# A DLRM tower on one core: cross products as nine shifted runs, and one small table moved from lookup to gather

## The diff under test

The cross products of a half tile were one VectorE instruction over 16 steps x 9 x 9 elements, with both operands broadcast. They become nine instructions, one for each turn: run `turn` multiplies fields A(turn), A(turn+1), ... (wrapping round) by the nine B fields, 16 x 9 elements. So that the wrap is a plain run, `raw` gets nine more columns ahead of its fields, filled by one more copy for each tile with a second copy of group A. The weights that meet the cross products have to stand in the same new order: ScalarE lays them out once, with 17 copies of diagonal runs and two for the folded part, which the first weight transposes and the load of the small tables wait for. The table of field 25 leaves the lookup and is gathered from every tile on, so that a tile from 2 on has 21 gathers in place of 20, and one lookup phase of 40 matmuls, 8 one-hot instructions and one sum in place of two phases with 50, 18 and two.

```diff
-ROWS8, ROWS10 = 1000, 1250
-TABLES8, TABLES10 = (9, 12, 16, 17, 23), (25,)
-ORDER = tuple(f for f in range(FIELDS) if f not in TABLES8 + TABLES10) + TABLES8 + TABLES10
-N8, N10 = len(TABLES8), len(TABLES10)
-NSMALL = N8 + N10
+SMALL_ROWS = 1000
+SMALL_TABLES = (9, 12, 16, 17, 23)
+ORDER = tuple(f for f in range(FIELDS) if f not in SMALL_TABLES) + SMALL_TABLES
+NSMALL = len(SMALL_TABLES)
 LARGE = FIELDS - NSMALL
-PER8, PER10 = 8, 10
-SMALL_PARTS = ROWS8 // PER8
-assert SMALL_PARTS * PER10 == ROWS10
-SMALL_BLOCKS8, SMALL_BLOCKS10 = N8 * PER8, N10 * PER10
-SMALL_CHUNKS = SMALL_BLOCKS8 + SMALL_BLOCKS10
+PER_PART = 8
+SMALL_PARTS = SMALL_ROWS // PER_PART
+SMALL_CHUNKS = NSMALL * PER_PART
...
-        raw = sb("raw", [P, STEPS, FIELDS])
+        raw = sb("raw", [P, STEPS, NA + FIELDS])
...
-        w1_rows = sb("w1_rows", [P, FIELDS * FIELDS])
+        w1_room = sb("w1_room", [P, (NC + 1) * CROSS])
+        w1_rows = w1_room[:, 0:FIELDS * FIELDS]
+
+        cross_sums = w1_room[:, :].rearrange("p (c a b) -> p c a b", a=NA, b=NB_)
...
+            sp.wait_ge(cross_laid, CROSS_COPIES + FOLDED)
+            sp.dma_start(small_rows[:, :].rearrange("p (f r) -> p f r", f=NSMALL),
+                         rows_small.rearrange("f (p a) k -> p f (a k)", a=PER_PART)).then_inc(small_rows_loaded, 16)
...
-                by_c = wide2[:, 0:NC, 0:CROSS].rearrange("p c (a b) -> p c a b", b=NB_)
                 rows_a = sums[:, :, 0:ROW_B].rearrange("p j (l m) -> p j l m", m=FIELDS)
                 rows_b = sums[:, :, ROW_B:ROW_C].rearrange("p j (l m) -> p j l m", m=WID_B)
                 for c in range(NC):
                     step(nc.vector.tensor_tensor(
-                        by_c[:, c], rows_a[:, C0 + c, :, B0:C0],
+                        cross_sums[:, c], rows_a[:, C0 + c, :, B0:C0],
                         rows_a[:, B0:C0, :, C0 + c].rearrange("p b a -> p a b"), ALU.add))
...
-                        by_c[:, c], by_c[:, c], rows_b[:, 0:NA, :, NB_ + c], ALU.add))
+                        cross_sums[:, c], cross_sums[:, c], rows_b[:, 0:NA, :, NB_ + c], ALU.add))
                 settle()
-
-                for n in range(FOLDED):
-                    step(nc.vector.tensor_copy(
-                        wide2[:, SHARES * n:SHARES * (n + 1), SECOND:FULL],
-                        wide2[:, UNFOLDED + n, 0:CROSS].rearrange("p (x r) -> p x r", r=FOLD)))
-                settle()
+                dve.sem_inc(cross_summed, 1)
...
-                for a in range(PER8):
-                    if a == 0:
-
-                        wait_for(dve, look_done, through(i, q, 2, 2 * more - 1))
+
+                wait_for(dve, look_done, through(i, q, 1, more))
+                for a in range(PER_PART):
                     nc.vector.tensor_scalar(
-                        onehot8[:, a].rearrange("p f n -> p (f n)"), ids_half[buf][:, 0:N8 * P],
+                        onehot[:, a].rearrange("p f n -> p (f n)"), ids_half[buf],
                         row_of[0:SMALL_PARTS, a:a + 1], None, ALU.is_equal).then_inc(onehot_ready, 1)
-                for a in range(PER10):
-                    if a == 0:
-
-                        wait_for(dve, look_done, through(i, q, 2, 2 * more))
-                    nc.vector.tensor_scalar(
-                        onehot10[:, a].rearrange("p f n -> p (f n)"), ids_half[buf][:, N8 * P:NSMALL * P],
-                        row_of[0:SMALL_PARTS, PER8 + a:PER8 + a + 1], None, ALU.is_equal).then_inc(onehot_ready, 1)
-
-            def add_parts(i, q, more, buf, group):
-
-                f, num = ((LARGE, N8), (LARGE + N8, N10))[group]
-                dve.wait_ge(look_done, through(i, q, 2, 2 * more + group + 1))
+
+            def add_parts(i, q, more, buf):
+
+                dve.wait_ge(look_done, through(i, q, 1, more + 1))
                 nc.vector.tensor_reduce(
-                    rows[buf][:, EMB * f:EMB * (f + num)].rearrange("p (f k) -> p f k", k=EMB),
-                    acc_look[:, 0:num * SPLITS * EMB].rearrange("p (f s k) -> p f k s", s=SPLITS, k=EMB),
+                    rows[buf][:, EMB * LARGE:EMB * FIELDS].rearrange("p (f k) -> p f k", k=EMB),
+                    acc_look[:, 0:NSMALL * SPLITS * EMB].rearrange("p (f s k) -> p f k s", s=SPLITS, k=EMB),
                     mybir.AxisListType.X, ALU.add).then_inc(look_added, 1)
...
-                    dve.wait_ge(look_added, through(i, q, 2, -2))
+                    dve.wait_ge(look_added, through(i, q, 1, -1))
 
                 wait_for(dve, half_ready, i * (HALVES * HALF_STEPS) + 2 * q * HALF_STEPS)
-                nc.vector.transpose(raw[:, :, :].rearrange("p t f -> p f t"),
+                nc.vector.transpose(raw[:, :, NA:NA + FIELDS].rearrange("p t f -> p f t"),
                                     rows[q % 2][:, :].rearrange("p (f t) -> p f t", t=EMB)
                                     ).then_inc(raw_ready, 1)
-                dve.wait_ge(raw_ready, i * TILES_PER_BLOCK + (q + 1))
+                dve.wait_ge(raw_ready, i * (2 * TILES_PER_BLOCK) + (2 * q + 1))
                 dve.sem_inc(rows_free, 1)
+
+                nc.vector.tensor_copy(raw[:, :, 0:NA], raw[:, :, NA:2 * NA]).then_inc(raw_ready, 1)
+                dve.wait_ge(raw_ready, i * (2 * TILES_PER_BLOCK) + (2 * q + 2))
                 if look:
-                    add_parts(i, q, -1, (q + 1) % 2, 0)
+                    add_parts(i, q, -1, (q + 1) % 2)
                 for h in range(2):
-                    if look and h == 1:
-                        add_parts(i, q, -1, (q + 1) % 2, 1)
-                    x = raw[:, HALF * h:HALF * (h + 1), :]
+                    steps_of = slice(HALF * h, HALF * (h + 1))
+                    x = raw[:, steps_of, NA:NA + FIELDS]
...
-                    nc.vector.tensor_tensor(
-                        dst[:, :, FIRST:FIRST + CROSS].rearrange("p t (a b) -> p t a b", b=NB_),
-                        x[:, :, A0:B0].unsqueeze(3).broadcast_to([P, HALF, NA, NB_]),
-                        x[:, :, B0:C0].unsqueeze(2).broadcast_to([P, HALF, NA, NB_]),
-                        ALU.mult).then_inc(half_ready, 1)
+                    for turn in range(NB_):
+                        nc.vector.tensor_tensor(
+                            dst[:, :, FIRST + NB_ * turn:FIRST + NB_ * (turn + 1)],
+                            raw[:, steps_of, turn:turn + NA], x[:, :, B0:C0], ALU.mult).then_inc(half_ready, 1)
...
-            def look_up(i, q, more, group):
-
-                onehot, num, per, first = ((onehot8, N8, PER8, 0), (onehot10, N10, PER10, SMALL_BLOCKS8))[group]
-                pe.wait_ge(onehot_ready, through(i, q, ONEHOTS, more * ONEHOTS + (PER8 if group == 0 else ONEHOTS)))
-
-                wait_for(pe, look_added, through(i, q, 2, 2 * more + group))
-                for f in range(num):
+            def look_up(i, q, more):
+
+                pe.wait_ge(onehot_ready, through(i, q, PER_PART, (more + 1) * PER_PART))
+
+                wait_for(pe, look_added, through(i, q, 1, more))
+                for f in range(NSMALL):
                     at = SPLITS * EMB * f
-                    for a in range(per):
+                    for a in range(PER_PART):
                         ins = nc.tensor.matmul(
                             acc_look[:, at:at + SPLITS * EMB], onehot[:, a, f, :],
-                            small_parts[:, first + per * f + a].rearrange("p s k -> p (s k)"),
-                            start=(a == 0), stop=(a == per - 1))
+                            small_parts[:, PER_PART * f + a].rearrange("p s k -> p (s k)"),
+                            start=(a == 0), stop=(a == PER_PART - 1))
...
+                pe.wait_ge(cross_laid, CROSS_COPIES + FOLDED)
...
-                    if isinstance(i, int) and i == 0 and n < 2:
-                        look_up(0, 0, 0, n)
-                    if look and n in (LOOK8_AFTER, LOOK10_AFTER):
-                        look_up(i, q, 0, int(n == LOOK10_AFTER))
+                    if isinstance(i, int) and i == 0 and n == 0:
+                        look_up(0, 0, 0)
+                    if look and n == LOOK_AFTER:
+                        look_up(i, q, 0)
...
+            def lay_cross():
+
+                act.wait_ge(cross_summed, 1)
+                for turn in range(NB_):
+                    for b0, num, a0 in ((0, NB_ - turn, turn), (NB_ - turn, turn, 0)):
+                        if num:
+                            first = a0 * NB_ + b0
+                            nc.scalar.copy(
+                                wide2[:, 0:NC + 1, NB_ * turn + b0:NB_ * turn + b0 + num],
+                                cross_sums.rearrange("p c a b -> p c (a b)")[
+                                    :, :, first:first + (NB_ + 1) * (num - 1) + 1:NB_ + 1]).then_inc(cross_laid, 1)
+                act.wait_ge(cross_laid, CROSS_COPIES)
+                for n in range(FOLDED):
+                    nc.scalar.copy(
+                        wide2[:, SHARES * n:SHARES * (n + 1), SECOND:FULL],
```

(41 more changed lines are left out.)

## The computation

```python
# 2048 samples, 26 fields, embeddings of 32 elements
e = jnp.stack([tbl_f[ids[:, f]] for f in range(26)], axis=1)
...
def _cin_layer(x_prev, x0, W, b):
    return jnp.einsum('bik,bjk,hij->bhk', x_prev, x0, W) + b[None, :, None]
x1 = _cin_layer(inputs, inputs, W1, b1)
x2 = _cin_layer(x1, inputs, W2, b2)
z = jnp.sum(jnp.concatenate([x1, x2], axis=1), axis=-1)
...
h = jnp.concatenate([z, dense_ctx], axis=1)
h = jnp.maximum(h @ W_top1 + b_top1, 0.0)
h = jnp.maximum(h @ W_top2 + b_top2, 0.0)
y = h @ W_top3
```

## Where the time went without the edit

| | before |
|---|---|
| median of 3 runs | 542.03 us (541.34 to 544.45) |
| profiled execution, its own time | 542.52 us |
| its span | 540.8 us |
| busy: TensorE matmul / VectorE / ScalarE / GpSimd | 482.0 / 367.7 / 179.9 / 363.3 us |
| indirect gathers (GpSimd) | 332, with 1092 ns busy each |
| TensorE clock granted, mean | 0.962 of full |

### Profiler output for the unedited kernel

How to read it: one execution, slowest core, us unless ns; L and a number is a source line. 1 busy time by engine, 2 the same in 40 slices (tenths; PEclk the granted TensorE clock), 3 DMA queues, 4 the chain that set the end, 5 groups by cost and what they waited for, 6 DMA issues and landing times.

```text
span 540.8 us, 12359 instructions
## 1 busy us (share of the span) xinstructions
PE 482.0 (89%) x4643; PEld 459.5 (85%) x4643; DVE 367.7 (68%) x1175; ACT 179.9 (33%) x515; POOL 363.3 (67%) x340
## 2 busy tenths in 40 slices
PE   3945555399999999999999999999999999999997
PEld 3525554399999999999999999999999999999996
DVE  5019999878686877869596858686868686748200
ACT  3742632133332424241424242424233332423332
POOL 6777877877777777777777777787778777500000
PEclk9986979599999999999999999999999999999999
DMA  7210015201212120202111121212121212000000
GB/s 211 67 15 12 11 23 129 49 15 20 47 19 47 18 50 12 53 11 42 21 30 33 21 42 20 44 19 44 20 45 18 45 17 49 11 10 5 9 5 3
DMA packets 25032, 18.39 MB, mean 34 GB/s; under 512 B 11024, under 2 KB 22604, under 8 KB 24879
## 3 DMA queue, kind: packets, MB, share of 16 engines
q0 software_dynamic: 10624, 5.46, 9.5%
q1 hardware_dynamic: 14382, 12.61, 7.5%
HBM read 15.48 MB, written 0.01 MB: 29 GB/s over the span
## 4 chain that ended last, share of the span: by engine, by line
PE 47%; SPq 24%; DVE 12%; DMA 6%; issue 5%; POOL 4%; ACT 1%; DVEq 0%
PE acc_first L720 16%; SPq L350 13%; PE acc_second L724 11%; SPq L347 11%; PE acc_look L658 6%; DMA trip<-trip 5%; POOL rows L378 4%; PE acc_mlp L790 3%; PE acc_mlp L799 3%; PE acc_mlp L791 3%; DVE late L466 2%; DVE diag L605 2%; DVE pairs L608 2%; PE acc_z L767 1%; PE acc_z L739 1%
## 5 line engine op out<-in xcount | busy, mean ns | idle before, releaser
L378 POOL DMA_INDIRECT rows<-in_tbl,ids_all x332 | 362.4, 1092 | 104.5 <-issue 102.5
L720 PE MATMUL acc_first<-diag,pairs 128*127 128x108 f32 x1024 | 205.2, 282 | 14.0 <-DVE pairs L615 14.0
L724 PE MATMUL acc_second<-diag,pairs 128*99 128x96 f32 x1024 | 171.8, 250 | 0.0
L720 PEld LDWEIGHTS acc_first<-diag,pairs 128*127 128x127 f32 x1024 | 155.7, 192 | 18.8 <-DVE pairs L615 14.9
L724 PEld LDWEIGHTS acc_second<-diag,pairs 128*99 128x99 f32 x1024 | 134.0, 168 | 0.0
L903 ACT COPY trip<-acc_first 127x432 f32<-127x432 f32 x128 | 66.5, 519 | 157.5 <-PE acc_second L724 157.3
L605 DVE COPY diag<-raw 32x416 f32<-32x416 f32 x128 | 71.5, 559 | 55.0 <-PE acc_second L724 51.7
L739 PE MATMUL acc_z<-trip,weights 127*128 127x128 f32 x832 | 97.1, 277 | 1.0 <-ACT weights L869 1.0
L739 PEld LDWEIGHTS acc_z<-trip,weights 127*128 127x128 f32 x832 | 94.1, 192 | 2.1 <-ACT weights L869 1.2
L608 DVE TENSOR_TENSOR pairs<-raw 128x288 f32<-128x288 f32 (+8 forms) x288 | 71.2, 317 | 0.0
L658 PE MATMUL acc_look<-sums 125*128 125x96 bf16 x700 | 35.9, 210 | 15.3 <-DVE sums L554 15.3
(11 more groups left out here) (97 smaller groups left out, 414.0 us busy)
## 6 DMA issues: line engine op xcount, KB each, us to landing
sums<-in_ids_small SPq DMA_DIRECT2D x15, 375.0 KB
rows<-in_tbl,ids_all POOLq DMA_INDIRECT x332
gram<-trip SPq DMA_DIRECT2D x112, 9.0 KB
pairs<-in_L_rec_W SPq DMA_DIRECT2D x1, 1664.0 KB, 6.8
trip<-trip SPq DMA_DIRECT2D x90, 13.5 KB
top<-in_W_top SPq DMA_DIRECT2D x2, 512.0 KB
sums<-in_rows SPq DMA_DIRECT2D x1, 625.0 KB
w_rows<-in_L_rec_W SPq DMA_DIRECT2D x1, 338.0 KB, 7.5
```

The source lines that it names most:

```text
L378: nc.gpsimd.indirect_dma_start(out=rows[t % 2][:, EMB * f:EMB * (f + 1)], out_offset=None, in_=tables[f], in_offset=bass.IndirectOffsetOnA ...
L720: nc.tensor.matmul(acc_first[n % 2][0:FIRST, FIELDS1 * G * x:FIELDS1 * G * (x + 1)], pairs[half % 2][:, t, 0:FIRST], diag[half % 2][:, t, ...
L724: ins = nc.tensor.matmul(acc_second[n % 2][0:SECOND, SECOND_FIELDS * G * x:SECOND_FIELDS * G * (x + 1)], pairs[half % 2][:, t, FIRST:COLS] ...
```

## A guess before measuring

The gathers were to become the bound: 14 more at 1.40 us, the last landing at 490, TensorE starting tile 15 at 500.3, 2.7 us before 503.0, span 538, time about 539.2. Predicted 539.0 us, range 534 to 545.

## Measured

Run time went up by 2.4%.

The changed kernel took 557.41 us (median of 4 runs, 551.9 to 561.16) against 541.94 (541.34 to 544.45) before: a ratio of 1.0245, 95% interval 1.0192 to 1.0299. It is slower by 2.5%, where a gain of 0.5% was forecast and the range ended at 545.

A forecast was written before the change was run, and what follows sets the result against it.

The forecast's parts named there:

- TensorE runs without a gap before and sets the end: Steady part and end before the change: TensorE works without a gap; last gather ended 468.5, its tile 15 began 503.0.
- the gathers, issued one behind the other at 1.40 us, fill 28.0 of a tile's 28.2 us: GpSimd before the change: gathers wait only for issue, 1.40 us each, so 20 fill 28.0 us of a 28.2 us tile.
- the bound would pass to the gathers: End of the changed kernel: the gathers become the bound and eat more than half of TensorE's 7.1 us gain.
- TensorE loses 7.1 us of lookup matmuls: TensorE: 14 x 10 lookup matmuls of 0.051 us go, 7.1 us; tile 15 could begin at 496, span end at 534.
- VectorE's nine products cost 2.0 us in place of 1.4 for each half: VectorE's cross products in each half tile: nine products cost some 2.0 us in place of 1.4.
- VectorE has idle time to take them: VectorE: about level overall, with ten one-hots (1.75 us) and a small sum saved; it idles between halves anyway.
- The new weight layout on ScalarE, about 4 us, is hidden: ScalarE's new layout: about 4 us, falling where TensorE waits for the first one-hots.
- GpSimd gains 14 gathers at 1.40, 19.6 us, so the last one ends at 488: GpSimd's gather chain: 14 more gathers at 1.40, 19.6 us; the last ends near 488 and lands at 490.
- From the last gather to the end, 50 us: End of the span: last gather near 488, TensorE's start of tile 15 at 500.3, span 538.
- The slower side at 545, by gathers of 1.6 us or a late start: Gathers: stretch to 1.6 us each or start late, last lands at 496, time 545; chance of slower 0.12.

## Looking back

### Why the prediction was wrong

The main cause: with the cross products as nine short instructions VectorE stays in them for 2.05 us in every half tile in place of 1.50, and GpSimd's indirect gathers that start in this stretch end only behind it. That lengthened the average gather from 1092 to 1156 ns (0.945 us is what one takes undisturbed) just when 14 more gathers had made their chain the one that sets the end. With the nine runs issued as one instruction on the same operands, and all the rest of the change kept, the kernel took 539.57 us in place of 557.41; with a second instruction added, whose results nobody reads and which makes the stretch 2.17 us long, it took 560.48.

Point by point:

- *TensorE runs without a gap before and sets the end; the gathers, issued one behind the other at 1.40 us, fill 28.0 of a tile's 28.2 us.* Right, though 28.2 is a little low (28.5 on average from tile 2 to tile 14). So was the turn that the bound would pass to the gathers: in the chain that ended last, TensorE had the largest share before (47%), and GpSimd with its issue gaps has 90% after.
- *TensorE loses 7.1 us of lookup matmuls.* The work went away (700 matmuls became 560; with the table move alone their busy time fell by 8.2 us, from 35.9 to 27.7), but it was not on the path any more.
- *VectorE's nine products cost 2.0 us in place of 1.4 for each half, and VectorE has idle time to take them.* The growth was right, 0.55 us for a forecast of 0.6 (2.05 against 1.50; the old product's row has 1.50 and not 1.4). The conclusion was not: VectorE's idle time pays for VectorE's own work, not for the time in which others wait for it.
- *The new weight layout on ScalarE, about 4 us, is hidden.* Right: its 19 copies took 5.0 us and TensorE's transposes of those weights began at 76.8 in place of 72.1, but tile 2 began on TensorE at 134.1, against 135.5 before.
- *GpSimd gains 14 gathers at 1.40, 19.6 us, so the last one ends at 488.* This is the step that failed. 1.40 was taken as a fixed price, though only 1.25 of it is the gather and its gap (0.945 and 0.30). The rest, an average of 0.147 in the kernel before, lay nearly all in gathers that met VectorE's products, and the change lengthened just those instructions. The chain grew by 40.4 us and not 19.6: 13.2 for 14 undisturbed gathers, 2.9 of gaps, and 24.3 of overrun (time above 0.945), which went from 48.7 to 73.0 us over all gathers. The last one ended at 508.9.
- *From the last gather to the end, 50 us.* Right: 50.5. The sum for it was loose: landing at 490, a transpose of 1.8 and 8.3 "in all" give 498.3 or 500.1, by whether the 8.3 takes the transpose in, and 500.3 was used. From the start of the transpose to TensorE's start it took 10.2 us, as the 10.3 used.
- *The slower side at 545, by gathers of 1.6 us or a late start.* The right kind of risk, sized too small: 6 us later is 0.2 more for 30 gathers, about two in a tile. The gathers came to 1.46 us each with their gap on average over all 346, 0.06 more than before, which is some 21 us, and the last one ended at 508.9.

The two halves of the change alone show how much of the forecast stood. With the table move alone the kernel took 539.84 us (ratio 0.9909, 0.9873 to 0.9945), its last gather ended at 490.3 and TensorE began tile 15 at 501.0, against 488, 500.3 and 539.2 forecast for the whole. With the nine runs alone it took 546.56 us (1.0070, 1.0031 to 1.0108). The two don't add up, a gain of 0.9% and a loss of 0.7% against a loss of 2.5% together, because the kernel before had 22 us to spare between its gathers and its matmuls at the end (503.0 less 468.5, less some 12 that pass from a last gather to TensorE's start when nothing else delays it; it was 11.6 after the change). The nine runs alone delayed the last gather by 27.4 us and TensorE by only 6.0. The table move used up this spare time, and the delay then reached the end in full.

Why half a microsecond more of products costs as much as it does can be followed in the timeline. A gather that starts at the very beginning of the products within C is often over 1.85 to 1.95 us later, as if let go after 1.0 us; with the gap of 0.30, the next one starts 1.0 to 1.1 us into the cross products. In a stretch of 1.50 us it is then mostly 0.25 to 0.36 us late, in one of 2.05 us 0.80 to 1.25. Other gathers wait from the beginning of C to the end of the cross products, and pay the longer stretch at once: 3.42 us before, 4.31 after. GpSimd before the change, then VectorE:

```profile
237.84 3.42 POOL L378 DMA_INDIRECT rows<-in_tbl,ids_all  x1 [0.30 <-issue]
...
237.78 1.25 DVE L612 TENSOR_TENSOR pairs<-raw 128x128 f32<-128x128 f32 x8
238.95 1.50 DVE L615 TENSOR_TENSOR pairs<-raw 128x1296 f32<-128x1296 f32 x1
```

And after it:

```profile
207.86 4.31 POOL L375 DMA_INDIRECT rows<-in_tbl,ids_all  x1 [0.31 <-issue]
...
207.80 1.26 DVE L595 TENSOR_TENSOR pairs<-raw 128x128 f32<-128x128 f32 x8
208.97 2.05 DVE L599 TENSOR_TENSOR pairs<-raw 128x144 f32<-128x144 f32 x9
210.94 2.26 DVE L588 COPY diag<-raw 32x416 f32<-32x416 f32 x4
```

The Trainium skill, page "SBUF — State Buffer", section "Who interferes with whom", has a rule for such waits: VectorE and GpSimd share one pair of SBUF ports; an instruction of VectorE with two SBUF inputs contends for it with one of GpSimd that reads SBUF, and against one in a mode that uses both pairs the other "fully blocks". The traces agree in part: 19 of 19 gathers that started in the nine runs were late and none of the 42 that started in the diagonal copies, which have one input, but only one of the 39 that started in the products within A and B, which have two. Where that page of the Trainium skill infers that a two-input product leaves the writing of DMA descriptors alone, these gathers, which also read their row numbers from SBUF, were not left alone.

What stays open: what exactly a held gather waits for in the products; why the gathers that start in the products within A and B, which have two SBUF inputs too, are hardly late (39 of them, 2.7 us in all, before the change); and why a wait from the beginning of C ends after 1.0 us in some tiles and only behind the cross products, or later still, in others.

### What to carry to other kernels

The mean time of an instruction is a price only while its neighbours stay as they are: look at the spread first (0.94 to 3.43 us for the same gather in the kernel before), find what the long ones overlap, and ask whether the change touches that. When GpSimd issues indirect gathers without a pause, judge an edit of VectorE's products also by the length of the stretch and not by VectorE's idle time alone; one instruction for nine saved 0.55 us in each half tile and with it 18 us of the kernel (539.6 against 557.4). And when two chains are within a few per cent of each other, move work from one to the other only after seeing what else will load the second.

### What the runs showed of the hardware

- An indirect gather of 128 rows took 0.945 us undisturbed and up to 4.95 us in the changed kernel (5.70 with the nine runs alone), where it started in products and went on through them into the one-hots. Of the 19 that started in the nine runs all but one ended 0.8 to 1.2 us after the runs did, that one 2.5.
- The stretch that holds a gather can consist of many instructions: all 19 gathers that started in nine of 299 ns were late, and all 21 that started in two of 1499 and 748 ns. None of these ended before the stretch did.
- Multiplications of one f32 input by a constant held gathers too, 18 of 20 behind runs of 226 ns. The Trainium skill, page "VectorE: DVE Perf Modes", section "What auto-detection actually checks", lets a single source and a destination in SBUF take the mode of both ports where their outer dimensions allow it; the drop from 299 to 226 ns for the same 144 elements fits this. One-hots on 16-bit operands (390 ns for 640 elements) made none of the 26 gathers late that started in them before the change, nor smaller ones (270 ns) any of 14, nor did the transposes; with the one-input products two of 22 that started in the one-hots were 1.1 us late, which stays unexplained.
- The kernels whose gathers set the end repeated less well here. Four runs of the changed kernel spread over 551.9 to 561.2 us and ten of the table move alone over 534.6 to 543.6, where 32 runs of the kernel before beside the experiments stayed within 541.2 and 546.8.
